# Router and experts of a token network: routed rows scattered into an expert-ordered table, in place of gathers per expert

**Profile.** The page is one execution under the profiler, slowest core; times in us unless marked ns, Lnnn a source line. Parts: engine busy times, 40 slices in busy tenths (PEclk is TensorE's granted clock), DMA queues, the critical chain, the costliest instruction groups (busy, mean ns, idle before and its releaser), DMA issues.

```text
span 366.6 us, 5220 instructions
## 1 busy us (share of the span) xinstructions
PE 234.1 (64%) x1104; PEld 150.9 (41%) x1104; DVE 136.8 (37%) x528; ACT 126.0 (34%) x418; POOL 219.8 (60%) x272
## 2 busy tenths in 40 slices
PE   2546998999999644986655666666565666662000
PEld 2223565556556344864333334444333434441000
DVE  2717878778777660321111111111111111111023
ACT  2525765666566322532222222222222222222000
POOL 6405434533543307788888888888888888886300
PEclk9865556555555555899999999999999999999555
DMA  7998778878867213555555555555555555555878
GB/s 231 354 295 273 238 258 272 265 245 281 282 197 254 75 36 107 97 92 91 94 90 93 95 97 97 92 89 91 94 91 93 95 97 97 92 84 59 225 189 315
DMA packets 29392, 57.83 MB, mean 158 GB/s; under 512 B 3776, under 2 KB 18624, under 8 KB 29376
## 3 DMA queue, kind: packets, MB, share of 16 engines
q1 hardware_dynamic: 17088, 38.77, 32.8%
q0 software_dynamic: 12288, 18.88, 30.7%
HBM read 39.91 MB, written 17.73 MB: 157 GB/s over the span
## 4 chain that ended last, share of the span: by engine, by line
POOL 27%; issue 23%; DMA 20%; PE 14%; DVE 9%; ACT 5%; SPq 1%; DVEq 0%; POOLq 0%; ACTq 0%
DMA sum<-tok_sb,index 12%; POOL sum L396 8%; POOL probs L384 7%; PE ps L649 7%; POOL row L384 6%; DMA tok_sb<-in_tok 5%; POOL rstd L317 3%; PE ps L658 3%; ACT row L584 2%; DMA wgu_sb<-sum 2%; DVE stats L456 1%; PE ps L636 1%; POOL shift L320 1%; DVE stats L442 1%; DMA probs<-table,index 1%
## 5 line engine op out<-in xcount | busy, mean ns | idle before, releaser
L396 POOL DMA_INDIRECT sum<-tok_sb,index x64 | 100.8, 1575 | 26.9 <-issue 17.4
L612 ACT ACTIVATE tok_sb<-ps 128x256 f32<-128x256 f32 x64 | 24.5, 383 | 133.8 <-DMA sum<-tok_sb,index 131.7
L746 PE MATMUL ps<-wgu_sb,probs 128*128 (+1 forms) x256 | 59.8, 358 | 0.1
L746 PEld LDWEIGHTS ps<-wgu_sb,probs 128*128 128x128 f32 x256 | 41.6, 196 | 8.9 <-issue 8.4
L315 POOL TENSOR_SCALAR ve<-mv 128x1 f32<-128x1 f32 x32 | 6.3, 197 | 59.7 <-DVE mv L465 57.4
L384 POOL DMA_INDIRECT probs<-table,index x32 | 31.7, 992 | 14.4 <-issue 8.5
L723 PE MATMUL ps<-wd_sb,tok_sb 96*128 (+1 forms) x128 | 40.1, 395 | 0.4 <-DVE tok_sb L535 0.4
L384 POOL DMA_INDIRECT row<-table,index x32 | 31.4, 982 | 9.7 <-issue 8.5
L636 PE MATMUL ps<-xn,tok_sb 64*128 64x256 f32 x128 | 31.9, 651 | 6.9 <-ACT xn L599 6.9
L732 PE MATMUL ps<-ident,probs 128*128 128x128 f32 x64 | 14.7, 314 | 33.8 <-DMA probs<-table,index 33.8
L541 DVE SCALAR_TENSOR_TENSOR tok_sb<-ps,probs,tok_sb 128x96 f32<-128x96 f32 x32 | 10.2, 318 | 68.9 <-ACT tok_sb L622 68.9
(11 more groups left out here) (77 smaller groups left out, 363.4 us busy)
## 6 DMA issues: line engine op xcount, KB each, us to landing
wgu_sb<-in_wgu SPq DMA_DIRECT2D x16, 768.0 KB, 5.0
tok_sb<-in_tok SPq DMA_DIRECT2D x16, 384.0 KB, 3.7
wd_sb<-in_wd SPq DMA_DIRECT2D x16, 384.0 KB, 5.6
wgu_sb<-sum SPq DMA_DIRECT2D x16, 256.0 KB, 5.7
table<-row SPq DMA_DIRECT2D x16, 160.0 KB, 1.8
sum<-wgu_sb SPq DMA_DIRECT2D x1, 2176.0 KB, 11.8
sum<-x SPq DMA_DIRECT2D x16, 128.0 KB, 3.5
out_x<-wgu_sb SPq DMA_DIRECT2D x8, 256.0 KB, 4.2
```

The costliest lines, as they stand in the source:

```text
L396: pool.indirect_dma_start(sums[n], bass.IndirectOffsetOnAxis(ap=index[:, e:e + 1], axis=0), ye[:, e % RING, :], None, compute_op=ALU.add). ...
L612: act.activation(ye[:, r, :], ye_ps(a), ACT.Copy).then_inc(ye_copied, 1)
L746: mm = pe.matmul(gu_ps(a), xeT[:, a, c * P:(c + 1) * P], wgu_sb[:, bass.ds(e, 1), c * 2 * INNER:(c + 1) * 2 * INNER], start=(c == 0), stop ...
```

**Timings so far.**

| | before |
|---|---|
| median of 3 runs | 365.02 us |
| the profiled execution's span | 366.6 us |
| PE busy | 234.1 us (64%) |
| POOL busy | 219.8 us (60%) |
| DVE busy | 136.8 us (37%) |
| ACT busy | 126.0 us (34%) |
| DMA | 57.83 MB, 158 GB/s over the span |
| chain that ended last | POOL 27%, issue 23%, DMA 20%, PE 14%, DVE 9%, ACT 5% |

**Computes.**

```python
x = x + xattn(layernorm(x), ctx, ctx)        # x: (32, 64, 256) float32, attention over the feature axis
x = x + moe(layernorm(x), router_weight, gate_proj, up_proj, down_proj)

def moe(x, ...):                             # 64 experts, inner size 96, top 8, CAP = 128 rows an expert
    xf = x.reshape(-1, 256)                  # 2048 tokens
    topw, topi = top_k(softmax(xf @ router_weight), 8); topw = topw / topw.sum(-1)
    # the choices are put in order by expert, and by token within one;
    # a choice whose place in its expert is not below CAP is dropped
    xe[expert, place] = xf[token]
    h = silu(xe @ gate_proj) * (xe @ up_proj)
    ye = h @ down_proj
    out[token] += ye[expert, place] * topw   # over the choices that were kept
```

**Modification.** The table is now ordered by expert: row (e + 1) * 128 + place for place of expert e, with one block more ahead of expert 0. In the router stage POOL scatters each tile's 128 rows eight times, once for each choice, straight from SBUF into that table; a choice beyond its expert's 128 places gets an index above the bound of the table and is not written. In the expert stage the sync engine's queue loads an expert's 128 rows by a plain DMA, and POOL does only the scatters with an add. The variance term, the shift, the attention's scaled values and the running counts move from POOL to DVE, which also works out the row numbers. The zeros and the weights are loaded later in the router stage. The loops of all engines are unrolled. The gathers read zeros at empty places before; now an empty place holds whatever the table held, and its result goes to a spare row. The diff, cut to its core:

```diff
-UNROLL = 4
+LASTROW = (EXPERTS + 1) * CAP - 1
+OUTSIDE = 1 << 20
 RING = 4
 XRING = 8
-LEAD = 7
 SUMS = 2
 GROUP = 4
 GROUPS = EXPERTS // GROUP
-AHEAD = 2
...
-    table = nc.dram_tensor("table", [TOKENS + P, ROW], F32, kind="Internal").ap()
+    table = nc.dram_tensor("table", [(EXPERTS + 1) * CAP, ROW], F32, kind="Internal").ap()
...
-            def publish(t, r):
-                sp.wait_ge(shares_ready, t + 1)
-                sp.wait_ge(row_ready, t + 1)
-                sp.dma_start(table[bass.ds(t * P, P), :], row[:, r, :]).then_inc(row_stored[r], 16)
+                sp.dma_start(sums[0][t * P:(t + 1) * P, :], x1[:, t % 2, :]).then_inc(x1_stored[t % 2], 16)
...
+            for t in range(TILES):
+                keep(t)
+                if t + RING < TILES:
+                    load(t + RING)
+                if t == RING - 1:
+                    sp.wait_ge(zeros_set, 1)
+                    sp.dma_start(sums[0][TOKENS:TOKENS + P, :], zeros[:, 0:D]).then_inc(zeros_stored, 16)
+                    for n in range(1, SUMS):
+                        sp.dma_start(sums[n].rearrange("(a p) d -> p a d", p=P),
+                                     zeros[:, 0:D].unsqueeze(1).broadcast_to([P, TOKENS // P + 1, D])
+                                     ).then_inc(zeros_stored, 16)
+                if t == TILES - RING:
+                    sp.wait_ge(zeros_stored, 16 * SUMS)
+                if RING <= t < TILES - RING:
+                    weights(t - RING)
+                if t >= TILES - RING:
+                    weights(2 * t - TILES)
+                    weights(2 * t - TILES + 1)
+            for r in range(RING):
+                sp.wait_ge(row_stored[r], 16 * TOPK * (TILES // RING))
+            for e in range(EXPERTS):
+                r = e % XRING
+                if e >= XRING:
+                    sp.wait_ge(h_ready, e - XRING + 1)
+                sp.dma_start(xe[r], table[(e + 1) * CAP:(e + 2) * CAP, :]).then_inc(gathered[r], 16)
...
-            def rstd(t, a, mv_ready, mv, ve_ready, ve, rstd_ready, out_, shift_ready, shift, times):
-                wait_apart(pool, mv_ready, t + 1)
-                pool.tensor_scalar(ve[:, a:a + 1], mv[:, a, 1:2], EPS, times, ALU.add, ALU.mult).then_inc(ve_ready, 1)
-                pool.wait_ge(ve_ready, t + 1)
-                pool.tensor_tensor(out_[:, a:a + 1], ve[:, a:a + 1], neg_half[:, :], ALU.pow).then_inc(rstd_ready, 1)
-                wait_apart(pool, rstd_ready, t + 1)
-                pool.tensor_scalar(shift[:, a:a + 1], mv[:, a, 0:1], out_[:, a:a + 1], -1.0, ALU.mult, ALU.mult
-                                   ).then_inc(shift_ready, 1)
...
+            def pow1(t):
+                a = t % 2
+                pool.wait_ge(ve1_ready, t + 1)
+                pool.tensor_tensor(rstd1[:, a:a + 1], ve1[:, a:a + 1], neg_half[:, :], ALU.pow).then_inc(rstd1_ready, 1)
+            def pow2(t):
+                a = t % 2
+                pool.wait_ge(ve2_ready, t + 1)
+                pool.tensor_tensor(rstd2[:, a:a + 1], ve2[:, a:a + 1], neg_half[:, :], ALU.pow).then_inc(rstd2_ready, 1)
+            def dispatch(t, choices):
+                r = t % RING
+                pool.wait_ge(row_ready, t + 1)
+                pool.wait_ge(shares_ready, t + 1)
+                pool.wait_ge(dest_row_ready, t + 1)
+                for k in choices:
+                    pool.indirect_dma_start(table, bass.IndirectOffsetOnAxis(ap=dest_row[:, r, k:k + 1].bitcast(U32), axis=0),
+                                            row[:, r, :], None, bounds_check=LASTROW, oob_is_err=False
+                                            ).then_inc(row_stored[r], 16)
+            def step(s, ok):
                 if ok(1):
-                    rstd2_of(s - 1, u - 1)
-                if ok(0):
-                    t, a, r = s, u % 2, u % RING
-                    pool.wait_ge(srec_ready, t + 1)
-                    reused(pool, mix_ready, t, 2)
-                    pool.tensor_tensor(vT[:, a, :].rearrange("p (n s) -> p n s", s=SEQ),
-                                       tok_sb[:, r, 2 * D:3 * D].rearrange("p (n s) -> p n s", s=SEQ),
-                                       srec[:, a, :].unsqueeze(2).broadcast_to([P, HALVES * DC, SEQ]), ALU.mult
-                                       ).then_inc(vT_ready, 1)
-                if ok(-2) and (not isinstance(s, int) or s >= 0):
-                    rstd1_of(s + 2, u + 2)
-                if ok(2):
-                    t, a, r = s - 2, (u - 2) % 2, (u - 2) % RING
-                    pool.wait_ge(chosen_ready, t + 1)
-                    if not isinstance(s, int) or t >= 1:
-                        pool.wait_ge(earlier_ready, t)
-                    reused(pool, rank_ready, t, RING - 1)
-                    pool.tensor_tensor(earlier[:, (r + 1) % RING, :], earlier[:, r, :], chosen[:, a, :], ALU.add
-                                       ).then_inc(earlier_ready, 1)
-            steps(pool, step, {2: lambda: pool.wait_ge(const_ready, CONSTS)})
-            def gather(e):
-                r = e % XRING
-                if e >= XRING:
-                    pool.wait_ge(h_ready, e - XRING + 1)
-                pool.indirect_dma_start(xe[r], None, table,
-                                        bass.IndirectOffsetOnAxis(ap=index[:, e:e + 1], axis=0)
-                                        ).then_inc(gathered[r], 16)
+                    pow2(s - 1)
+                if ok(4):
+                    dispatch(s - 4, range(TOPK // 2))
+                if ok(-2):
+                    pow1(s + 2)
+                if ok(4):
+                    dispatch(s - 4, range(TOPK // 2, TOPK))
+            steps(pool, step, {})
...
             pool.wait_ge(index_ready, 1)
-            pool.wait_ge(zeros_stored, 16 * (SUMS + 1))
-            for r in range(RING):
-                pool.wait_ge(row_stored[r], 16 * (TILES // RING))
-                pool.wait_ge(x1_stored[r % 2], 16 * (TILES // 2))
-            for e in range(LEAD):
-                gather(e)
+            pool.wait_ge(zeros_stored, 16 * SUMS)
+            for n in range(2):
+                pool.wait_ge(x1_stored[n], 16 * (TILES // 2))
             for e in range(EXPERTS):
-                if e + LEAD < EXPERTS:
-                    gather(e + LEAD)
                 scatter(e)
...
+                if n1:
+                    dve.wait_ge(mv1_ready, t0 + 1)
+                    dve.tensor_scalar(ve1[:, a0:a0 + 1], mv1[:, a0, 1:2], EPS, SCALE ** -2, ALU.add, ALU.mult
+                                      ).then_inc(ve1_ready, 1)
+                if n2:
+                    dve.wait_ge(mv2_ready, t + 1)
+                    dve.tensor_scalar(ve2[:, a:a + 1], mv2[:, a, 1:2], EPS, None, ALU.add).then_inc(ve2_ready, 1)
+                if sl:
+                    dve.wait_ge(dest_split, 2 * t3 + 2)
+                    dve.tensor_copy(dest_half[:, a3, :, :], dest_parts[:, a3, :, :]).then_inc(dest_half_ready, 1)
+                if sl:
+                    dve.scalar_tensor_tensor(dest[:, a3, :], dest_parts[:, a3, 1, :], float(CAP),
+                                             dest_parts[:, a3, 0, :], ALU.mult, ALU.add).then_inc(slot_ready, 1)
+                    dve.tensor_scalar(dest_over[:, a3, :], dest_parts[:, a3, 0, :], float(CAP), float(OUTSIDE),
+                                      ALU.is_ge, ALU.mult).then_inc(over_ready, 1)
                 if ro:
                     dve.wait_ge(logits_ready, t2 + 1)
                     dve.reduce_max(lbias[:, a2:a2 + 1], logits_ps(a2), axis=AX.X, negate=True).then_inc(lbias_ready, 1)
-                if sl:
-                    dve.wait_ge(dest_split, 2 * t3 + 2)
-                    dve.tensor_copy(dest_half[:, a3, :, :], dest_parts[:, a3, :, :]).then_inc(dest_half_ready, 1)
+                if n2:
+                    dve.wait_ge(rstd2_ready, t + 1)
+                    dve.tensor_scalar(shift2[:, a:a + 1], mv2[:, a, 0:1], rstd2[:, a:a + 1], -1.0, ALU.mult, ALU.mult
+                                      ).then_inc(shift2_ready, 1)
                 if sm:
                     dve.wait_ge(probs_ready, HALVES * DC * (t1 + 1))
-                    reused(dve, vT_ready, t1, 2)
                     dve.reciprocal(srec[:, a1, :], ssum[:, a1, :]).then_inc(srec_ready, 1)
                 if sl:
+                    dve.wait_ge(slot_ready, t3 + 1)
+                    dve.wait_ge(over_ready, t3 + 1)
+                    dma_reused(dve, row_stored, t3, RING, TOPK)
+                    dve.tensor_tensor(dest_row[:, r3, :], dest[:, a3, :], dest_over[:, a3, :], ALU.add
+                                      ).then_inc(dest_row_ready, 1)
+                if sm:
+                    dve.wait_ge(srec_ready, t1 + 1)
+                    reused(dve, mix_ready, t1, 2)
+                    dve.tensor_tensor(vT[:, a1, :].rearrange("p (n s) -> p n s", s=SEQ),
+                                      tok_sb[:, r1, 2 * D:3 * D].rearrange("p (n s) -> p n s", s=SEQ),
```

(180 more changed lines are left out.)

48 lines of the change are left out of this document (14 added, 34 removed).

**Forecast.** Before, PE set the router stage and POOL the expert stage; after, POOL would replace PE in the router stage. 365 + 75 (router stage) - 55 (expert stage) = 385 us; the forecast was 390 us, range 358 to 450 us.

**Effect.** Change in run time: +10.6%.

The changed kernel takes 405.09 us (median of 4 runs, 403.97 to 406.56), the kernel before 365.41 us (median of 4, on the same chips). The ratio is 1.1057, with a 95% interval of 1.0992 to 1.1121: slower by 10.6%.

What follows compares the result with a forecast made beforehand.

Steps and rivals of the forecast that it cites:

- the 0.99 + 0.27 us of a gather: Router stage: the price taken for each of 128 scatters on POOL, 161 us in all.
- the powers left on POOL: Router stage: 32 power operations still on POOL at 0.71 us each, bringing its work from 161 to 184 us.
- The sum was 30 us: Router stage: scatters begin near 30 us, POOL has 184 us of work, and the stage ends near 212 us.
- The way to the other side: Router stage: out-of-bounds rows cost POOL little, 64 dispatches at 0.5 us save 31 us, giving 354 us; faster 0.18.
- The gain in the expert stage: Expert stage: taking 64 gathers off POOL saves 64 x 0.85, about 55 us.
- the sum at 385 us: Whole kernel: 365 us before, plus 75 in the router stage, minus 55 in the expert stage.
- 3.8 / 2 = 1.9 us for two scatters in flight: Expert stage: the time per expert set by scatter landings, beside POOL's 1.85 us and PE's 1.9 us.
- 2.2 us an expert with waits: Expert stage: time per expert taken after the change, waits included, against 3.1 us before.
- The likeliest time: Whole kernel: 390 us, a little above the sum of 385 us.
- The upward lean: Router stage: at a scatter with an add's 1.58 us per dispatch, the stage would be 75 us longer still.
- The rest of the change: Unrolling and shorter POOL chains gain little; DVE takes about ten small operations per tile, staying below POOL's 11.6 us.

**Why the prediction was right, and which term was off.**

The forecast was 390 us, between 358 and 450 us, and slower with a chance of 0.75. The kernel took 405.09 us against 365.41, a ratio of 1.1057 (1.0992 to 1.1121).

**The main cause: in the router stage, where POOL was not the limit before, it now has 128 indirect DMAs to issue.** The prediction priced a dispatch (one scatter of 128 rows into the expert-ordered table) at the 0.99 + 0.27 us of a gather and let 128 of them, with the powers left on POOL, end the router stage at 212 us in place of 137.6. They cost 0.989 us with 0.29 us of issue, 163.4 us in all; the last one ended at 215.1 us, and the first expert's rows were asked for at 216.3: 78.7 us later than before, where 75 were forecast. With the dispatches left out of a kernel whose routing was left out too, the time was 333.93 us, and with all 128 put in but every row out of bounds 404.02 us: the instructions alone cost 70.1 us. In the traces of this pair the router stage differs by 70.7 us. Of the rest of the 78.7 us, 5.3 are in the kernel without dispatches already, for stores that land late and are told of below (with the dispatches in, they end long before the stage does), and 2.7 us appear only with the bytes. With 40.8 us gained in the expert stage the span grew by 38.0 us. Against a kernel with the gathers put back and all the rest of the change kept, the swap costs 30.7 us by the spans (404.6 and 373.9 us).

That the stage's end came out so near is in part luck. The sum was 30 us, where the first dispatch was to start, and 184 us, which is 214 and not 212. The first dispatch started at 35.5 us, 5.5 us later; the powers between the dispatches took 13 us (22 of 0.58 us) and not 23; and POOL waited for about 4 us. The errors cancel.

The Trainium skill, in the page Perfetto Trace Analysis, section DMA Instruction — SWDGE (GPSIMD), says that the profiler's end of such an instruction is the moment at which the last of the DSPs has written its descriptors, not the moment at which the data has moved. This case's traces agree: a dispatch takes a median 0.973 us with 10.5 MB behind the 128 of them and 0.973 us with next to nothing, and a scatter with an add ends on POOL after 1.54 us and lands a median 4.0 us after its start.

**The way to the other side was closed.** The prediction allowed that rows out of bounds might cost POOL little, 0.5 us a dispatch in the later tiles, which would have given 354 us (below the 358 us at which its own range began, though it gave "faster" a chance of 0.18). They cost the full price: a median 0.979 us for the 22 dispatches between 60 and 90 us, with 3.41 MB on the software queue, and 0.972 us for the 36 from 150.8 us on, when almost nothing was written any more. Only 10.5 MB (the software queue's 18.92 MB less the 8.39 of the scatters with an add) of the 21 MB offered (16384 rows of 1280 bytes) were written.

**The gain in the expert stage was over-sized: 55 us forecast, 40.8 measured.** This is the term that put the sum at 385 us. The step that failed is "3.8 / 2 = 1.9 us for two scatters in flight", from which it took 2.2 us an expert with waits. The scatters started 2.51 us apart. A scatter does not start at the landing of the one two experts back, but 0.73 us after it: read one by one in the trace, 45 of the 62 scatters that have such a one start 0.73 us after its landing, and none sooner. The landings took 4.13 us in the mean (median 4.0), against a median of 3.8 before. That makes (4.13 + 0.73) / 2 = 2.43 us; leaving out the last scatter, which waits for the one just before it and starts 5.67 us after it, the starts lie 2.46 us apart. So the term left out the time from a landing to the next start. (A slip goes with it: the prediction's 3.1 us before less 2.2 us is 0.9 us an expert, and it counted 0.85.) The timeline of POOL's scatters in the changed kernel (start us, duration) shows the rhythm and one long landing:

```profile
272.74 1.54 POOL L323 DMA_INDIRECT sum<-tok_sb,index  x1 [0.32 <-ACT tok_sb L551]
275.69 1.54 POOL L323 DMA_INDIRECT sum<-tok_sb,index  x1 [1.41 <-DMA sum<-tok_sb,index]
277.53 1.54 POOL L323 DMA_INDIRECT sum<-tok_sb,index  x1 [0.30 <-ACT tok_sb L551]
280.23 1.54 POOL L323 DMA_INDIRECT sum<-tok_sb,index  x1 [1.16 <-ACT tok_sb L551]
282.11 1.54 POOL L323 DMA_INDIRECT sum<-tok_sb,index  x1 [0.34 <-ACT tok_sb L551]
286.64 1.54 POOL L323 DMA_INDIRECT sum<-tok_sb,index  x1 [2.99 <-ACT tok_sb L551]
```

From a scatter to the one two further it is 4.8, 4.5, 4.6 and then 6.4 us: the scatter that starts at 280.23 us lands after 5.68 us, at 285.91, and the one that waited for it starts at 286.64. The page of the profile puts most of these waits down to ACT's copy of the result, and the name misleads: counted from the start of the stage, the ninth copy, at 240.22 us, stands just ahead of the seventh scatter, at 240.87. The seventh result had been copied long before; that copy of the ninth and that scatter both wait for the landing of the fifth scatter (ACT waited 82.8 us for landings in all), and the copy, ending last, gets the name. With four sum tables in place of two (two of them left out of the final sum), so that a scatter waits for the one four experts back, the starts came 1.85 us apart and the time fell to 374.36 us.

The trace also shows what goes with the long landings in mid-stage. Five scatters between 240 and 370 us land after more than 4.3 us: those that start at 250.5, 280.2, 282.1, 310.5 and 339.3 us, after 5.1, 5.7, 4.8, 4.7 and 5.4 us. Within each of these times lies a packet of 16 KB on the instruction queue (q8); there are four of them, at 253.4, 283.8, 313.2 and 342.1 us. Three other scatters in flight at these packets land in 3.9 to 4.2 us. The kernel before, where PE, DVE and ACT went through the experts in loops of eight experts a pass, has no such packet between 175 and 330 us and no landing over 3.9 us there. So the full unrolling may cost something here, an estimated 5 us in all (4.7 us is what the landings that held up the next scatter take above the median); that the instruction packets are the cause was not tried.

Before the change this limit was hidden: a gather of 0.99 us stood between any two scatters, POOL's own cycle was (346.1 - 148.5) / 63 = 3.14 us, and two scatters back lay 6.3 us behind. Taking the gathers away could therefore not give 1.26 us an expert, only the 0.63 us down to the landing's rhythm: 63 x 0.63 = 39.6 us of the 40.8.

The Trainium skill, in the page DMA: Bandwidth & Descriptors, section Anatomy of one DMA — SWDGE (gpsimd) path, gives about 2.0 us and a further microsecond for each 436 KB for a transfer issued by GpSimd; by that page a scatter of 128 rows of 1 KB would take an estimated 2.3 us. The trace has 3.7 us at the least and 4.0 us at the median for a scatter with an add, and the measurement decides.

**The likeliest time was set a little above the sum for the wrong reason.** The prediction leaned upwards because a dispatch might have the price of a scatter with an add, 1.58 us. It had the gather's price, a mean 0.989 against 0.992 us. The time came out above the sum because of the expert stage, 14 us short, and because of the router stage, 4 us longer than forecast. The upward lean was luck.

**The rest of the change shows little in this kernel, but for a reason that was not forecast.** DVE stayed below POOL (17.55 of 30 us busy in the middle of the stage against POOL's 24.01 and its issue). Where the gathers were put back and only the moved operations, the later weights and the unrolled loops stayed, the time was 374.79 us against 367.35: the index was ready 5.7 us earlier, and the first gather started 7.7 us later, because the last tile's rows took 17.8 us to land behind weight loads that had been moved to the end of the stage; the prediction gave those loads no price. In the changed kernel neither shows, since the last dispatch ends 29 us after the index is ready, at 186.0 us.

**What to carry to other kernels.**

Count the instructions that a change puts on POOL and price each at the same kernel's own indirect DMAs: here 1.26 to 1.28 us with issue for 128 rows gathered or scattered, written or dropped, and 1.84 us for a scatter with an add. Then set the sum against the stage that it is put into: 163 us of dispatches do not fit into a stage of 137.6 us, though POOL was busy only 45% of it (from 30 to 120 us), and 128 dispatches in place of 64 gathers are twice the instructions. When an engine is freed, look next for the wait that its old work hid, and price a wait for a landing as landing time plus the restart (here 4.1 + 0.73 us). A wait that the profile names after an engine may be the landing that released that engine as well.

**What the hardware showed that was not expected.**

- An indirect DMA of 128 rows costs POOL the same with all rows out of bounds (0.973 us, 404.02 us in all) as with half of them written (0.973 us, 405.09 us). The software queue counted 15360 packets both times, with 8.47 MB and with 18.92 MB.
- An indirect scatter without an add takes POOL 0.97 us for 128 rows of 1280 bytes, with an add 1.54 us for 128 rows of 1024 bytes.
- With twice as many scatters allowed in flight a scatter took longer to land (median 4.9 us in place of 4.0), the DMA engines were busy 94% of the time in place of 68%, and the expert stage was still 41.7 us shorter.
- A scatter that waited for the landing of an earlier one started 0.73 us after it, 45 times of 62.
- A store of 160 KB landed in a median 1.8 us, at most 3.4, where weight loads were spread over the router stage; behind loads bunched at its end the last four took 5.0, 8.3, 13.1 and 17.8 us.
- In the changed kernel the five landings of scatters over 4.3 us between 240 and 370 us (the median is 4.0) each span a packet of 16 KB on the instruction queue, and three other scatters span one and land in 3.9 to 4.2 us; a cause is not shown.
